# Edge attention in a four-layer graph network: halves split row-wise and turned by DMA

**Profiler page.** The page is one execution under the profiler, slowest core; times in us unless marked ns, Lnnn a source line. Parts: engine busy times, 40 slices in busy tenths (PEclk is TensorE's granted clock), DMA queues, the critical chain, the costliest instruction groups (busy, mean ns, idle before and its releaser), DMA issues. The chain is left out here.

```text
span 3031.8 us, 65133 instructions
## 1 busy us (share of the span) xinstructions
PE 2814.5 (93%) x23792; PEld 1844.4 (61%) x23792; DVE 1926.5 (64%) x3431; ACT 1563.2 (52%) x2442; POOL 594.0 (20%) x392
## 2 busy tenths in 40 slices
PE   8899899998989999898997999798999999979998
PEld 6667677777767776776774444474444544544443
DVE  4489798888979898898994322353545566644222
ACT  4378676777867677787773322222323333323222
POOL 0001111010111101011110022102444454530222
PEclk9999999999999999999998999899999999999999
DMA  4221111111111111111102355411122233313554
GB/s 160 84 66 38 38 37 38 61 50 38 38 38 37 38 48 46 55 37 38 37 19 97 114 201 197 145 45 59 74 96 95 97 107 99 124 47 114 183 201 149
DMA packets 92252, 248.88 MB, mean 82 GB/s; under 512 B 10592, under 2 KB 29024, under 8 KB 80736
## 3 DMA queue, kind: packets, MB, share of 16 engines
q1 hardware_dynamic: 92000, 245.39, 24.3%
HBM read 195.39 MB, written 38.44 MB: 77 GB/s over the span
## 5 line engine op out<-in xcount | busy, mean ns | idle before, releaser
L756 DVE SCALAR_TENSOR_TENSOR att_pt_low<-att_ps_t,att_pt_high 128x512 f16<-128x512 f32 (+1 forms) x1056 | 633.6, 641 | 105.2 <-ACT att_pt_high L725 88.9
L725 ACT ACTIVATE att_pt_high<-att_ps_t 128x512 f16<-128x512 f32 (+1 forms) x1056 | 538.7, 559 | 292.5 <-PE att_ps_t L657 290.5
L657 PE MATMUL att_ps_t<-all_ident,att_scores 128*128 128x128 f32 (+1 forms) x3872 | 541.5, 280 | 74.8 <-issue 68.5
L763 DVE CUSTOM_DVE_ANT_0 att_scores<-att_slots,att_adj 128x1024 f32<-128x1024 f32 x528 | 574.1, 1088 | 12.1 <-PE att_slots L669 11.5
L731 ACT ACTIVATE att_scores<-att_scores,att_nmax 128x1024 f32<-128x1024 f32 x528 | 553.8, 1049 | 11.0 <-DVE att_nmax L769 11.0
L669 PE MATMUL att_slots<-l_kk,att_q 128*128 128x512 f16 x2112 | 498.5, 359 | 7.0 <-DMA att_q<-att_q_raw 5.6
L657 PEld LDWEIGHTS att_ps_t<-all_ident,att_scores 128*128 128x128 f32 (+1 forms) x3872 | 412.1, 140 | 111.9 <-issue 75.4
L1298 PE MATMUL a_ps<-l_y,a_adj 128*128 128x512 f16 (+1 forms) x1936 | 431.1, 382 | 9.0 <-DVE a_adj L1312 4.7
L639 PE MATMUL att_ps_pv<-l_vv,att_pt_high 128*128 128x129 f16 (+1 forms) x3872 | 433.9, 221 | 0.4 <-DVE att_pt_low L756 0.4
L639 PE MATMUL att_ps_pv<-l_vv,att_pt_low 128*128 128x65 f16 (+1 forms) x3872 | 403.8, 193 | 0.0
L639 PEld LDWEIGHTS att_ps_pv<-l_vv,att_pt_high 128*128 128x128 f16 (+1 forms) x3872 | 351.8, 98 | 63.5 <-issue 2.5
(11 more groups left out here) (140 smaller groups left out, 3243.2 us busy)
## 6 DMA issues: line engine op xcount, KB each, us to landing
l_adj<-in_adj_cols SPq DMA_DIRECT2D x44, 1408.0 KB, 6.2
att_adj<-in_adj SPq DMA_DIRECT2D x22, 1354.0 KB, 6.3
l_adj_tiles<-in_adj SPq DMA_DIRECT2D x22, 1354.0 KB, 5.9
p_x_in<-x SPq DMA_DIRECT2D x66, 256.0 KB, 2.7
att_q<-att_q_raw SPq DMA_DIRECT2D x88, 128.0 KB, 2.3
a_xres<-x SPq DMA_DIRECT2D x44, 256.0 KB, 2.8
scores_rows<-edge_raw SPq DMA_DIRECT2D x8, 842.0 KB, 3.5
p_x_in<-in_x SPq DMA_DIRECT2D x22, 256.0 KB, 2.7
```

Source lines behind the costliest of these rows:

```text
L657: mm = nc.tensor.transpose(ps_t[0:r, g % 2, (k % GB) * P:(k % GB + 1) * P], sp_sb[:, h % 2, k * P:k * P + r], ident[:, :])
L725: nc.scalar.activation(pt[0][:, g, 0:w], ps_t[:, g % 2, 0:w], ACT.Copy, scale=P_S) \
L756: nc.vector.scalar_tensor_tensor(out=pt[1][:, g, 0:w], in0=ps_t[:, g % 2, 0:w], scalar=P_S, in1=pt[0][:, g, 0:w], op0=ALU.mult, op1=ALU.su ...
L763: nc.vector.tensor_tensor_reduce(out=sp_sb[:, h % 2, lo:lo + width], in0=slots[:, (NC * h + c) % 2, 0:width], in1=adj[:, u, lo:lo + width] ...
```

**Starting point.**

- median of three runs: 3,034.66 us (3,029.17 to 3,035.41)
- span of the profiled execution: 3,031.8 us
- busy in the span: PE / DVE / ACT / POOL: 93% / 64% / 52% / 20%
- edge attention in the span: from about 2,073 us; last row maximum at 2,682.2 us
- two late row maxima of successive tiles (L1141): 2,560.10 and 2,584.43 us, 24.3 us apart
- longest total wait in it: ScalarE's high half (L1074) for the turned block of TensorE (L1014), 230.9 us
- VectorE's waits for GpSimd's mask bias: 22.6 us in two waits of the first tiles, 13.3 us the longest

**Task.**

```python
# x: 2708 x 512 float32; adj: 2708 x 2708, symmetric, 0 or 1
node_att = softmax(x @ node_w, axis=0)
h = x @ edge_w
e = h @ h.T
e = where(adj > 0, e, NEG_BIG)
edge_att = softmax(e, axis=1)
output = adj * (node_att * edge_att) @ (x @ weight) + bias
x = layernorm(x + output)
```

**Modification.** The transposes on TensorE and their PSUM tile go. ScalarE and VectorE now split the weighed probabilities in the layout in which they lie (rows on partitions), chunk by chunk, into two float16 tiles of 128 x 2,816. The sync engine's queue turns each chunk of each half with a DMA transpose, six for a row tile, into one pair of turned tiles that TensorE's products read; a chunk is turned once the products of the tile before have used its place. All halves of a tile are made in that tile's own step. The mask bias moves from GpSimd to VectorE, one tile ahead. The normalized output keeps one buffer in place of two, and the degree sum writes its unused output over the high half.

```diff
-    def __init__(self, s):
+    def __init__(self, s, outs=2):
+        self.outs = outs
...
-        self.out = s.sb("x_out", [P, 2, D])
+        self.out = s.sb("x_out", [P, outs, D])
...
-        if not (isinstance(m, int) and m == 0):
+        if self.outs == 1 and not is_tile(m, u, 0):
+
+            wait_apart(pool, self.stored[1 - u], 16 * (m + u), self.power_ready)
+        elif not (isinstance(m, int) and m == 0):
 
...
-        nc.gpsimd.tensor_scalar(out=self.out[:, u, :], in0=self.r[:, :], scalar1=self.mv[:, 0:1],
+        nc.gpsimd.tensor_scalar(out=self.out[:, u % self.outs, :], in0=self.r[:, :], scalar1=self.mv[:, 0:1],
...
-        junk = s.sb("junk", [P, N], F16)
         xres = s.sb("xres", [P, 2, D])
         sc = s.sb("scores", [P, 2, N])
-        pt = [s.sb(f"pt_{a}", [P, 2, BANK], F16) for a in ("high", "low")]
+        part = [s.sb(f"part_{a}", [P, NP], F16) for a in ("high", "low")]
+        pt = [s.sb(f"pt_{a}", [P, T, P], F16) for a in ("high", "low")]
...
-        norm = Norm(s)
+        norm = Norm(s, outs=1)
         slots = s.ps("slots", [P, 2, CHUNK])
-        ps_t = s.ps("ps_t", [P, 2, BANK])
         ps_o = s.ps("ps_o", [P, 2, BANK])
...
+            def turn(m, u):
+
+                t = 2 * m + u
+                for c in range(NC):
+                    k = keys_of(c)
+                    if not is_tile(m, u, 0):
+                        wait_apart(sp, used, NC * (t - 1) + c + 1, pad_clear)
+                    for a, made in enumerate((part_high, part_low)):
+                        wait_apart(sp, made, NC * t + c + 1, pad_clear)
+                        sp.dma_start_transpose(pt[a][:, k, :], part[a][:, k.start * P:k.stop * P]) \
+                            .then_inc(pt_turned[c], 16)
...
                     norm.store(sp, out_rows, *before(*before(*before(m, u))))
+                turn(*before(m, u))
...
+            nc.gpsimd.memset(part[0][:, N:NP], 0.0).then_inc(pad_high, 1)
+            pool.wait_ge(pad_high, 1)
+            nc.gpsimd.memset(part[1][:, N:NP], 0.0).then_inc(pad_clear, 1)
             norm.exponent(nc, pool)
 
             def prepare(m, u):
                 t = 2 * m + u
-                if not is_tile(m, u, 0):
-
-                    wait_apart(pool, slot_free, NC * t, norm.power_ready)
-                if not (isinstance(m, int) and m == 0):
-                    wait_apart(pool, adj_loaded[u], 16 * m, norm.power_ready)
-                nc.gpsimd.tensor_scalar(out=bias[:, :], in0=adj[:, u, :], scalar1=0.0, scalar2=BIG2 * Q_S * Q_S,
-                                        op0=ALU.is_le, op1=ALU.mult).then_inc(bias_ready, 1)
                 if not (isinstance(m, int) and m == 0):
                     pool.wait_ge(r_ready, t - 1)
...
-            def turn(m, u, g):
-                t = 2 * m + u
-                n = NG * t + g
-                if g % 2 == 0:
-                    pe.wait_ge(weighed, NC * t + g // 2 + 1)
-                if not (isinstance(n, int) and n < 2):
-                    pe.wait_ge(pt_low, n - 1)
-                for k in GROUPS[g]:
-                    r = rows_of(k)
-                    mm = nc.tensor.transpose(ps_t[0:r, g % 2, (k % GB) * P:(k % GB + 1) * P],
-                                             sc[:, u, k * P:k * P + r], ident[:, :])
-                mm.then_inc(turned, 1)
-
-            def multiply(m, u, g):
-                t = 2 * m + u
-                pe.wait_ge(pt_low, NG * t + g + 1)
-                if g == 0 and not (isinstance(m, int) and m == 0):
-                    pe.wait_ge(r_ready, t - 1)
-                for k in GROUPS[g]:
-                    r = rows_of(k)
-                    for a, b in ((0, 0), (0, 1), (1, 0)):
-                        mm = nc.tensor.matmul(
-                            ps_o[:, u, :], pt[a][0:r, g % 2, (k % GB) * P:(k % GB + 1) * P],
-                            sup[b][0:r, k, :], start=k == 0 and a + b == 0,
-                            stop=k == T - 1 and a == 1)
-                mm.then_inc(used, 1)
-
             def products(m, u):
-                for g in range(NG):
-                    multiply(m, u, g)
-                    if g + 2 < NG:
-                        turn(m, u, g + 2)
+                t = 2 * m + u
+                for c in range(NC):
+                    pe.wait_ge(pt_turned[c], 32 * (t + 1))
+                    if c == 0 and not (isinstance(m, int) and m == 0):
+                        pe.wait_ge(r_ready, t - 1)
+                    for k in range(*keys_of(c).indices(T)):
+                        r = rows_of(k)
+                        for a, b in ((0, 0), (0, 1), (1, 0)):
+                            mm = nc.tensor.matmul(ps_o[:, u, :], pt[a][0:r, k, :], sup[b][0:r, k, :],
+                                                  start=k == 0 and a + b == 0, stop=k == T - 1 and a == 1)
+                    mm.then_inc(used, 1)
 
             def first(m, u):
                 for c in range(NC):
                     scores(m, u, c, 0)
 
             def both(m, u, band):
-                for c in range(NC - 1):
+                for c in range(NC):
                     scores(m, u, c, band)
-                turn(*before(m, u), 0)
-                turn(*before(m, u), 1)
-                scores(m, u, NC - 1, band)
                 products(*before(m, u))
 
-            def last(m, u):
-                turn(m, u, 0)
-                turn(m, u, 1)
-                products(m, u)
-
-            tiles(pe, first, both, last)
+            tiles(pe, first, both, products)
...
-            def exp(m, u, c):
-                t, (lo, width) = 2 * m + u, CHUNKS[c]
-                if c == 0:
-                    act.wait_ge(nmax_ready, t + 1)
-                    if not (isinstance(m, int) and m == 0):
-                        act.wait_ge(ssum_ready, t - 1)
-                nc.scalar.activation(sc[:, u, lo:lo + width], sc[:, u, lo:lo + width], ACT.Exp,
-                                     bias=nmax[:, :], accum_out=esum[:, u, c:c + 1]).then_inc(exp_done, 1)
-
-            def high(m, u, g):
-                n = NG * (2 * m + u) + g
-                act.wait_ge(turned, n + 1)
-                if not (isinstance(n, int) and n < 2):
-                    act.wait_ge(used, n - 1)
-                w = P * len(GROUPS[g])
-                nc.scalar.activation(pt[0][:, g % 2, 0:w], ps_t[:, g % 2, 0:w], ACT.Copy, scale=P_S) \
-                    .then_inc(pt_high, 1)
+            def exp(m, u):
+                t = 2 * m + u
+                for c, (lo, width) in enumerate(CHUNKS):
+                    if c == 0:
+                        act.wait_ge(nmax_ready, t + 1)
+                        if not (isinstance(m, int) and m == 0):
+                            act.wait_ge(ssum_ready, t - 1)
+                    nc.scalar.activation(sc[:, u, lo:lo + width], sc[:, u, lo:lo + width], ACT.Exp,
+                                         bias=nmax[:, :], accum_out=esum[:, u, c:c + 1]).then_inc(exp_done, 1)
+
+            def high(m, u):
+                t = 2 * m + u
+                for c, (lo, width) in enumerate(CHUNKS):
+                    act.wait_ge(weighed, NC * t + c + 1)
+                    if c == 0:
+                        act.wait_ge(degree_ready, t + 1)
+                    nc.scalar.activation(part[0][:, lo:lo + width], sc[:, u, lo:lo + width], ACT.Copy, scale=P_S) \
+                        .then_inc(part_high, 1)
...
             def sum_degree(m, u):
+
                 t = 2 * m + u
                 if not (isinstance(m, int) and m == 0):
                     act.wait_ge(adj_loaded[u], 16 * m)
                 if not is_tile(m, u, 0):
-                    act.wait_ge(degree_ready, t)
-                nc.scalar.activation(junk[:, :], adj[:, u, :], ACT.Copy, accum_out=degree[:, bass.ds(t, 1)]) \
+                    for c in range(NC):
+                        act.wait_ge(pt_turned[c], 32 * t)
+                nc.scalar.activation(part[0][:, 0:N], adj[:, u, :], ACT.Copy, accum_out=degree[:, bass.ds(t, 1)]) \
                     .then_inc(degree_ready, 1)
...
+                sum_degree(m, u)
+                high(m, u)
...
             def both(m, u, band):
-                back = before(m, u)
-                sum_degree(*back)
                 copy_raw(m, u, 1, band)
-                high(*back, 0)
                 copy_raw(m, u, 2, band)
-                for c in range(NC):
-                    high(*back, 2 * c + 1)
-                    exp(m, u, c)
-                    if 2 * c + 2 < NG:
-                        high(*back, 2 * c + 2)
-
-            def last(m, u):
+                exp(m, u)
                 sum_degree(m, u)
-                for g in range(NG):
-                    high(m, u, g)
-
-            tiles(act, first, both, last)
+                high(m, u)
...
         def _(dve):
+            def prepare(m, u):
+                t = 2 * m + u
+                if not (isinstance(m, int) and m == 0):
+                    dve.wait_ge(adj_loaded[u], 16 * m)
```

(153 more changed lines are left out.)

**Outcome.** The kernel now needs 3.0% less time.

The changed kernel took 2,943.48 us (median of 4 runs, 2,940.11 to 2,946.41), against 3,035.03 us for the kernel before on the same chip: a ratio of 0.9703, 95% interval 0.9689 to 0.9717, or 91.5 us less. The profiled executions have spans of 3,031.8 and 2,941.3 us, 90.5 us apart, and all of it lies between the third layer's attention and the end.

What follows compares the result with a forecast made beforehand. TensorE was taken to set the pace, busy 156.88 of 170 us in a late stretch. Terms 60 + 30 - 15 = 75 us off took 3,034.66 to 2,960 us, range 2,925 to 3,080.

Steps and rivals of the forecast that it cites:

- The transposes, 60 us forecast: Third layer's attention, TensorE: removing 22 transposes per row tile over 22 tiles was counted as 60 us off.
- The weight loads: Of TensorE's transposes: said to pace them, summing to 46.8 us in some 17.5 tiles, 59 us over 22.
- The products' waits, 30 us forecast: TensorE's waits for the low half before the products: some 30 us over the stage, removed by an intervening score stage.
- The bias itself, put at 3 us on VectorE: Mask bias, 9.3 us on GpSimd: estimated 3 us on VectorE, which stays under 17 of 24.3 us between tiles.
- Hole, start and end, 15 us of loss forecast: Third score chunk waits for the mask in the last third of tiles, about 1 us each; with start and end 15.
- The price of the DMA transposes: Sync queue: 1.44 MB a tile, an estimated 5.5 us at 261 GB/s, fitting between split and products even at three times 5.9.
- The slower outcome: DMA transposes go in short pieces, six take over 30 us, every tile waits: near 3,100 us; slower had chance 0.31.

**Why the prediction was right.**

The prediction was 2,960 us, range 2,925 to 3,080, from three terms: 60 us for the transposes taken off TensorE, 30 us for the products' waits, minus 15 us for a new hole, the start and the end. It came to 2,943.48 us against 3,035.03.

**The main cause.** The gain has two causes. Some 50 us are the time that 484 float32 transposes took on TensorE, the engine that sets the pace: put back into the changed kernel beside the work, with nothing waiting for them, they cost 49.6 us. Some 39 us came from moving the mask bias off GpSimd: made alone in the kernel before, that took 3,032.8 us to 2,993.5. It removed two things. One is rivalry between GpSimd and VectorE: a GpSimd pass of the old size that nothing reads, added to that kernel, brought it back to 3,024.1 us, 30.6 us more (1.4 to 1.7 us a tile in most, and 8.1 us in one tile where TensorE stood 4.63 us and its granted clock was 0.53 behind that). The other is the start, where VectorE had stood 22.6 us in two waits for GpSimd's bias. The split depends on the order: with the DMA transposes made first, the bias left on GpSimd and the node attention in its old place the kernel took 2,976.65 us, 56.3 us less than before, and the bias added 33.2 us.

**The transposes, 60 us forecast: 49.6 us measured.** The weight loads that were taken as their pace had a mean of 139 ns, but in the run with the transposes added a tile took 2.4 us longer in the first two bands, which is 0.11 us for each of 22, or an estimated 53 us over 22 tiles. In the last band it was 1.5 us, as TensorE would have stood there anyway. That the work leaves the engine that sets the pace was right; the loads' duration was not its price, and the term was a fifth too large.

**The products' waits, 30 us forecast: 31 us gone, but the prediction did not say what made them.** The step said that they would go because a whole score stage would lie between the split and its products. That is shown: with the new layout and the bias left on GpSimd these waits were 0.0 us, against 31.1 before. But the bias on VectorE alone, with the old layout and the old order, also brought them to 2.0 us, so in the whole change they were removed twice. Their origin was VectorE's weighing: one chunk a tile took 5.3 to 5.7 us in place of 1.2 while GpSimd's pass ran, and the low halves stood behind it. The prediction saw the weighing's mean of 2,445 ns and GpSimd as its rival, and used both only to say that VectorE had time enough; it had no term for what the bias move is worth to TensorE. (The bias itself, put at 3 us on VectorE, took 1.56 us.) What the new layout gives is slack, and it ends: in the changed kernel with the bias back on GpSimd, the tiles of 28.2 us kept their length although the weighings took nearly three times as long (3,128 ns against 1,115), and those of 21.3 us took 24.0 to 27.0 us.

**Hole, start and end, 15 us of loss forecast: an estimated 8 us of gain.** This was the step that was worst: 91.5 us less 53 and 31 leaves some 8 us. The hole came as forecast: TensorE stood 1.2 to 1.9 us before the third score chunk of the last six tiles, against 0.3 to 1.0 us before, 5.5 us more in all. So start and end gained some 13 us. The start was wrong because the 22.6 us for which VectorE waited on GpSimd's bias in the first tiles were put at nothing: with the bias on VectorE alone the first three row maxima of the stage lay 45.3 us apart in place of 61.9. In the changed kernel it is 49.4 us, as VectorE now makes the first tile's low halves and the node attention before the second tile's masks, and TensorE stands 5.8 us. Behind the last maximum 349.5 us became 344.1, but 4.2 us of that are transposes: with them added to the changed kernel it was 348.3.

So the time fell inside the range with errors in both directions: transposes too dear by some 7 to 10 us, start and end too low by far more. That the total came within 17 us of the forecast is in part luck.

**The price of the DMA transposes, taken to be about 6 us a tile and hidden: hidden, and 7 us.** The queues' time rose from 24.3% of 3,031.8 us to 30.3% of 2,941.3 us, 154 us of all 16 engines, 7.0 us a tile. One transpose of a chunk landed in 3.2 us, six were issued in 8.9 us, and the halves lay ready 2 to 9 us before their products. The slower outcome, that six transposes take over 30 us a tile, did not come.

The Trainium skill, "DMA: Bandwidth & Descriptors", section "Latency and other measured facts", has 261 GB/s for DMA transposes with a non-contiguous middle dimension and about 350 to 400 GB/s for contiguous ones. Here 1.44 MB in 7.0 us of the queues' engine time is about 205 GB/s, beside the other transfers, and the measurement decides. The conclusion that they hide holds with either.

**What to carry to other kernels.**

When an elementwise instruction has a mean far above others of its size, look at what the neighbour engine does in that time before giving it slack in a sum: here a GpSimd pass that TensorE never reads kept TensorE standing 31 us, through VectorE. Work that only changes layout and sits on the engine that sets the pace can go to the DMA engines if a whole stage lies between producer and reader; the timeline tells whether it does (here 13 us from the first issue to the first reader). And test the two halves of a change apart, in both orders: here each was worth some 33 to 56 us, depending on which came first, and either one removed the 31 us of waits that were credited to one of them.

**What the hardware showed that was not expected.**

- VectorE and GpSimd: a float32 product of two SBUF operands, 1,024 wide, that started 3.15 us into GpSimd's pass took 5.59 us and ended 0.59 us before it, against 1.21 us outside. VectorE's low half, which reads PSUM and one SBUF operand, took its usual 0.69 us inside the same pass. The Trainium skill, "SBUF — State Buffer", section "SBUF: two separate sides", calls the port pair that the two engines share an exclusive lock, held for the whole instruction, and counts among its users the VectorE instructions with two SBUF inputs, against a GpSimd instruction that reads SBUF. The trace agrees: 5.59 against 1.21 us with two, 0.69 us with one.
- The same mask bias took GpSimd 9.33 us and VectorE 1.56 us, a factor of six for one 128 x 2,708 float32 pass (a comparison with zero, then a product). It is not GpSimd's price for every pass of this size: another one in the same kernel, a product and a sum, took 2.46 us.
- The transposes moved in packets of about 248 bytes: 128,127 more packets and 31.7 MB more than before, 971 packets for each of 132 transposes.
- TensorE's clock fell from 1.00 to 0.50 behind a wait of 3.93 us in the last band, and 24 score matmuls took 6.10 us in place of 3.53; behind the changed kernel's waits of 1.2 to 1.9 us in that band the 24 matmuls kept their 3.53 us. The slower clock so cost 2.6 us on top of the 3.9 us of the wait. At the start it fell in both kernels: 24 score matmuls took 5.53 us behind a wait of 9.40 us before the change, and 5.00 us behind 5.83 us after it.
